# A small language-model tower: repeated columns made by the transposes, epsilon on VectorE, attention lists in another order

## The chip, the cores and the metric

The kernel runs on one core of a Trainium2 chip. The metric is device time in microseconds (us) from start to end of one launch. Engines are named as in the profile: PE is TensorE's matmuls, PEld its weight loads, DVE VectorE, ACT ScalarE, POOL GpSimd, SP SyncE, which here only issues DMAs.

## The reference, cut to what matters

16 sequences of 128 tokens, 2048 rows of D = 192 columns, all float32.

```python
e = word_emb[ids] + pos_emb + type_emb[types]
h = layer_norm(e) * gamma + beta
x = layer_norm(h)                       # first norm, no scale
qkv = x @ w_qkv.T                       # 12 heads of 16 columns
p = softmax(q @ k.T / 4)                # per sequence and head, 128 x 128
h = h + (p @ v) @ w_proj.T + b_proj
x = layer_norm(h)                       # second norm
pc, pu = softmax(x @ Wsc + bsc), softmax(x @ Wsu + bsu)     # two routers of 4 experts
common = ffn(x, expert argmax(pc))      # 192 -> 768 -> 192, gelu
dropped = rank of the row by max(pc) within its expert >= 512
unique = ffn(x, expert argmax(pu))
out = h + common + dropped * unique
```

## The kernel before, in words

One tile is one sequence: 128 rows on the 128 partitions. Every engine has a list of its own; `each_step(body)` calls that list's `body(i)` for i from -9 to 24, and each function in it acts on one tile n if `within(n, NT)`, with NT = 16. Nothing orders the engines but semaphores (`wait_ge` on what a producer counts up with `then_inc`), so the order of the calls in each `body` is the order of work on that engine. These orders are written out by hand.

**Attention, one tile a step.** POOL fetches word rows (`word_rows`), adds positions (`embedding`), computes 1/sqrt(variance + eps) for three norms of three different tiles at once (`roots`: L389 adds eps, L392 is the power), and makes the normalised rows (`first_norm` L400, `second_norm` L411). A row has 192 columns: the array of PE takes 128 at a time, so a transposed row is kept as 128 columns and 64, and the 64 stand twice, to fill the second 128. The kernel makes the second copy where the rows are made: `first_norm` writes columns 0 to 191 and again 128 to 191 into places 192 to 255, and `normalised` on DVE (L796) does the same for attended rows. `transposed` (L1167, L1168) then turns two full 128 x 128 blocks. The second norm's rows need no second copy: their columns 192 to 255 hold ones, of which one makes the router's bias.

PE's list per step: `turn` (L1215) transposes probabilities, three blocks for each of four groups of three heads; `values_of` makes values (L1173), the projection of attended rows (L1306 to L1309) and the router's logits (L1318, L1319); `embedded_t`, `attended_t` and `second_t` transpose rows; `scores` (L1197) is 12 fp32 matmuls in four row groups of the array; `weighted` (L1260) is 12 fp32 matmuls in four column groups; `keys_of`, `queries_of`; `turned_back` (L1285). ACT's: exponentials `exps` (L529), copies `turned` (L538) of transposed probabilities, `attended` (L565), `queries` (L520), `rows_hi` (L547, the high halves in fp16), `second_rows` (L557). DVE's: `maxima` (L829), the low halves `rows_lo` (L763), `keys_out`, `values_out`, `normalised`, `residual`, the norms' statistics, `logits_out` (L816), and in every second step a piece of the experts' weights (`piece_lo` L723).

**Routing and experts.** After the last logits DVE sorts rows into 19 tiles for the first router (TC) and 15 for the second (TU). For each of the 34 tiles POOL gathers rows from `xrows` in DRAM (L467, 256 columns, written by SP at L348 and L349), PE transposes them (`rows_t`), applies the first layer in 30 fp16 matmuls (L1173) and the second (L1429: six fp32 matmuls of 192 columns for the first router; L1425 to L1427: 18 fp16 matmuls for the second), and POOL scatters the result with an addition (L479). `rows_t(t + 1)` stands in PE's list between the second layer of tile t - 2 and the first layer of tile t.

## Time and profile before

| | |
|---|---|
| median of 3 runs (lowest, highest) | 322.0 us (321.62, 322.14) |
| profiled execution | 322.7 us, span 320.9 us |
| PE busy | 259.1 us (81%), 3448 instructions |
| DVE, ACT, POOL busy | 238.0 (74%), 203.5 (63%), 192.9 (60%) |
| mean granted TensorE clock | 0.943 |

The span runs from the first to the last instruction. The ends of matmuls are modelled, so their starts tell the pace. An operation is shown as out<-in: for a matmul, the moving operand, then the stationary one. An fp32 transpose is one instruction in these records.

### The profile page before, as it was taken

To read this page: it belongs to the slowest core of one execution; us is meant where nothing else is said; L and a number is where in the kernel's file an instruction comes from. 1 tells how busy PE (TensorE), PEld (TensorE's weight loads), DVE (VectorE), ACT (ScalarE), POOL (GpSimd) and SP (SyncE) were. 2 spreads that over 40 slices of the span, in tenths; PEclk is the share of its full clock that TensorE was granted. 3 is DMA by queue.
4 is the path that set the end of the run, shared out by engine and by line. 5 is a ranking of instruction groups with operands and counts; after the bars stand their busy time and mean duration, and the time that the engine had idled before them with its cause. 6 is when DMAs were issued, how large, how long until landed. Compare 5 with 4: busy or idle time off the path is not lost.

```text
span 320.9 us, 9979 instructions
## 1 busy us (share of the span) xinstructions
PE 259.1 (81%) x3448; PEld 230.5 (72%) x3448; DVE 238.0 (74%) x661; ACT 203.5 (63%) x603; POOL 192.9 (60%) x208
## 2 busy tenths in 40 slices
PE   0068788999999999986406999998999999999930
PEld 0057667777777777864305999998999999889820
DVE  2577999798989898665584677789888777767620
ACT  1217787979797989892532544555666677887810
POOL 5678557677877565426027155665866767776450
PEclk9999999999999999999555899999999999999995
DMA  4761003413411011112973033332663214441000
GB/s 90 227 270 34 21 26 96 162 43 117 139 45 44 29 32 31 32 33 70 325 298 96 20 60 54 45 54 42 165 158 57 51 36 64 63 71 28 2 1 0
DMA packets 18289, 25.95 MB, mean 81 GB/s; under 512 B 6560, under 2 KB 14464, under 8 KB 18240
## 3 DMA queue, kind: packets, MB, share of 16 engines
q1 hardware_dynamic: 10944, 17.03, 15.9%
q0 software_dynamic: 7296, 8.28, 13.9%
q8 instruction: 29, 0.48, 0.6%
q14 instruction: 20, 0.16, 0.2%
HBM read 19.38 MB, written 7.01 MB: 82 GB/s over the span
## 4 chain that ended last, share of the span: by engine, by line
PE 50%; POOL 12%; DVE 12%; ACT 9%; issue 9%; DMA 3%; DVEq 0%; POOLq 0%; ACTq 0%
PE bank L1173 18%; PE bank L1429 11%; ACT probs L529 7%; POOL xn L400 4%; PE bank L1167 3%; POOL rstd L392 3%; PE bank L1425 2%; POOL h L375 2%; PE bank L1197 2%; PE bank L1426 2%; PE bank L1168 2%; PE bank L1427 2%; DMA h<-in_word,ids_sb 2%; POOL xn L411 2%; PE bank L1215 2%
## 5 line engine op out<-in xcount | busy, mean ns | idle before, releaser
L479 POOL DMA_INDIRECT out<-y,idx_out x34 | 55.5, 1634 | 42.8 <-DVE y L1104 38.2
L623 ACT ACTIVATE stage<-bank,b_sb 128x128 f32<-128x128 f32 x204 | 56.9, 367 | 22.0 <-PE bank L1173 22.0
L1173 PE MATMUL bank<-xg_hi,w 128*128 128x128 f16 x612 | 62.6, 223 | 0.0
L1173 PE MATMUL bank<-xg_lo,w 128*128 128x128 f16 x408 | 60.6, 223 | 0.0
L529 ACT ACTIVATE probs<-bank,negmax 128x128 f32<-128x128 f32 x192 | 53.5, 406 | 5.5 <-DVE negmax L829 5.5
L1173 PEld LDWEIGHTS bank<-xg_hi,w 128*128 128x128 f16 x612 | 53.2, 100 | 0.3
L467 POOL DMA_INDIRECT xg<-xrows,idx_in x34 | 36.9, 1086 | 14.1 <-issue 9.4
L1429 PE MATMUL bank<-e,stage 128*128 x228 | 41.3, 331 | 0.9 <-DVE yb L1097 0.9
L1173 PEld LDWEIGHTS bank<-xg_lo,w 128*128 128x128 f16 x408 | 40.7, 100 | 0.0
L829 DVE TENSOR_REDUCE negmax<-bank 128x3 f32<-128x384 f32 x64 | 34.4, 546 | 5.6 <-PE bank L1197 5.0
L1215 PE MATMUL bank<-ident,probs 128*128 128x128 f32 x192 | 33.6, 286 | 5.8 <-ACT probs L529 5.2
L1429 PEld LDWEIGHTS bank<-e,stage 128*128 128x128 f32 x228 | 36.6, 190 | 1.0 <-issue 1.0
L603 ACT ACTIVATE xg_hi<-bank 128x256 f16<-128x256 f32 x34 | 13.0, 381 | 33.1 <-PE bank L1168 32.9
L389 POOL TENSOR_SCALAR vare<-mv 128x3 f32<-128x3 f32 x22 | 5.7, 260 | 41.0 <-DVE mv L716 40.9
L1215 PEld LDWEIGHTS bank<-ident,probs 128*128 128x128 f32 x192 | 20.3, 143 | 13.4 <-ACT probs L529 13.4
L400 POOL TENSOR_SCALAR xn<-h,mv,rstd 128x192 f32<-128x192 f32 (+1 forms) x30 | 28.0, 940 | 1.6
L538 ACT ACTIVATE probs_t<-bank 128x384 f32<-128x384 f32 x64 | 27.6, 596 | 0.0
L1082 DVE COPY w<-e_w 128x2304 f16 x34 | 25.8, 759 | 2.1 <-issue 2.1
L1167 PE MATMUL bank<-ident,xn 128*128 128x128 f32 x32 | 10.5, 329 | 18.9 <-DVE xn L859 15.6
L1116 DVE SCALAR_TENSOR_TENSOR k_sb<-stage,v_sb 128x768 f16<-128x768 f32 x15 | 14.4, 959 | 14.4 <-ACT v_sb L631 14.4
L1425 PE MATMUL bank<-e,v_sb 128*128 x90 | 22.2, 247 | 1.7 <-DVE yb L1099 1.6
L1426 PE MATMUL bank<-e,v_sb 128*128 x90 | 22.4, 249 | 0.0
(218 smaller groups left out, 718.5 us busy)
## 6 DMA issues: line engine op xcount, KB each, us to landing
w_f<-in_wexp SPq DMA_DIRECT2D x8, 768.0 KB, 4.7
e<-in_wexp SPq DMA_DIRECT2D x4, 576.0 KB, 6.0
out<-h SPq DMA_DIRECT2D x16, 96.0 KB, 1.7
xrows<-xn SPq DMA_DIRECT2D x16, 96.0 KB, 1.9
h<-in_wexp SPq DMA_DIRECT2D x2, 576.0 KB, 7.2
stage<-in_wqkvp SPq DMA_DIRECT2D x2, 448.0 KB, 3.6
b_sb<-in_b SPq DMA_DIRECT2D x1, 768.0 KB, 8.6
probs<-in_wexp SPq DMA_DIRECT2D x1, 576.0 KB, 3.9
```

The source lines that it names most:

```text
L400: pool.tensor_scalar(xn[:, n % 2, to:to + D - lo], h[:, n, lo:], mv[:, at, 1, 0:1], rstd[:, at, 1:2], ALU.subtract, ALU.mult).then_inc(s_x ...
L467: pool.indirect_dma_start(out=xg[:, g % GB, :], out_offset=None, in_=xrows, in_offset=bass.IndirectOffsetOnAxis(ap=idx_in[:, g:g + 1], axi ...
L479: pool.indirect_dma_start(out=out, out_offset=bass.IndirectOffsetOnAxis(ap=idx_out[:, o:o + 1], axis=0), in_=y[:, o % YB, :], in_offset=No ...
L529: ins = act_e.activation(probs[:, r, c, :], bank[:, r, c * P:(c + 1) * P], ACT.Exp, bias=negmax[:, r, c:c + 1], scale=1.0)
L538: act_e.activation(probs_t[:, r, :, :].rearrange("p c k -> p (c k)"), bank[:, r, 0:QC], ACT.Copy).then_inc(s_PTe[r], 1)
L623: ins = act_e.activation(act[:, par, f * P:(f + 1) * P], bank[:, 2 * par + half, (f % 3) * P:(f % 3 + 1) * P], ACT.Gelu, bias=b1_sb[:, ds( ...
L829: dve.tensor_reduce(negmax[:, r, :], bank[:, r, 0:QC].rearrange("p (c k) -> p c k", c=CH), AX, ALU.max, negate=True).then_inc(s_max[r], 1)
L1173: ins = pe.matmul(out_ap, lhs, rhs, start=(n == 0), stop=(n == 4))
L1215: ins = pe.transpose(bank[:, r, c * P:(c + 1) * P], probs[:, r, c, :], ident[:, :])
L1425: pe.matmul(to, ah, wh, start=(c == 0), stop=False)
L1426: pe.matmul(to, ah, wl, start=False, stop=False)
L1429: ins = pe.matmul(to, act[:, 1 - par, c * P:(c + 1) * P], wide(e_2[:, ds(found[o], 1), c * D:(c + 1) * D]), start=(c == 0), stop=(c == FC ...
```

## The change

- `transposed_twice` takes the place of `transposed` for the first norm's rows, attended rows and gathered rows. It transposes columns 0 to 127, then makes columns 128 to 191 twice with two ordinary matmuls against the identity, one into partitions 0 to 63, one into 64 to 127. So `xn`, `xg` and `xrows` are 192 columns wide, `first_norm` and `normalised` write once, SP issues one DMA a tile for `xrows`, and the gather brings 192 columns. `second_t` keeps `transposed`.
- `variances` on DVE adds eps; `vare` has two buffers; `roots` on POOL only takes the power.
- The lists of POOL, ACT, DVE and PE have another order. On PE values, projection and router stand behind the keys, the second norm's transposes ahead of the scores, and only one group of probabilities is turned after the queries of the same step. On DVE `rows_lo` is last, ahead of all four maxima of the next step.
- In the last step DVE copies the transposed probabilities (`turned_last`) instead of ACT; the last tile's second-norm rows get a buffer of their own, and the last two routers write to banks 0 and 1, one behind the other.

The diff, without declarations and counts of semaphores that follow from it:

```diff
@@ line 201
+x2t_last = att[:, :].rearrange("p (a t) -> p a t", a=2)
@@ line 344
         if within(n, NT):
...
-            upto(sp, s_x, 32 * n)
+            upto(sp, s_x, 16 * n)
...
-            sp.dma_start(xrows[ds(n * P, P), D:DX], xn2[:, n % 2, P:D]).then_inc(s_x, 16)
@@ line 383
     def roots(n):
-        upto(pool, s_mv[0], clip(n + 1, NT))
-        upto(pool, s_mv[1], clip(n, NT))
-        upto(pool, s_mv[2], n - LAG + 1)
-        pool.tensor_scalar(vare[:, :], mv[:, n % 2, :, 1], EPS, None, ALU.add).then_inc(s_ve, 1)
...
-        pool.tensor_tensor(rstd[:, n % 2, :], vare[:, :], minus_half[:, :], ALU.pow).then_inc(s_rs, 1)
+        pool.tensor_tensor(rstd[:, n % 2, :], vare[:, n % 2, :], minus_half[:, :], ALU.pow).then_inc(s_rs, 1)
...
-        for lo, to in ((0, 0), (P, D)):
-            pool.tensor_scalar(xn[:, n % 2, to:to + D - lo], h[:, n, lo:], mv[:, at, 1, 0:1], rstd[:, at, 1:2],
-                               ALU.subtract, ALU.mult).then_inc(s_xn, 1)
+        pool.tensor_scalar(xn[:, n % 2, :], h[:, n, :], mv[:, at, 1, 0:1], rstd[:, at, 1:2],
+                           ALU.subtract, ALU.mult).then_inc(s_xn, 1)
@@ line 437
     def body(i):
-        if i < -1:
-            return
-        if within(i + 4, NT + LAG):
-            roots(i + 4)
-        if within(i + 3, NT):
-            first_norm(i + 3)
-        if 3 <= i + 7 < NT:
+        if 6 <= i + 7 < NT:
             word_rows(i + 7)
-        if within(i - 2, NT):
-            second_norm(i - 2)
-        if within(i + 6, NT):
+        if 5 <= i + 6 < NT:
             embedding(i + 6)
+        if 3 <= i + 5 < NT + LAG:
+            roots(i + 5)
+        if 2 <= i + 4 < NT:
+            first_norm(i + 4)
+        if within(i - 1, NT):
+            second_norm(i - 1)
     each_step(body)
@@ line 532
     def turned(n, r):
-        if within(n, NT):
+        if within(n, NT - 1):
@@ line 543
         if within(n, NT + 3):
...
+            upto(act_e, s_Q, clip(n, NT))
@@ line 552
             if n < NT - 2:
...
+            elif n < NT - 1:
+                act_e.wait_ge(s_R, 1)
...
-                act_e.wait_ge(s_R, n - NT + 3)
-            act_e.activation(x2t[:, :, :].rearrange("p a t -> p (a t)"), bank[:, X2_BANK, 0:DX],
+                act_e.wait_ge(s_T, NT + 3)
+            rows = x2t if n < NT - 1 else x2t_last
+            act_e.activation(rows[:, :, :].rearrange("p a t -> p (a t)"), bank[:, X2_BANK, 0:DX],
@@ line 570
     def body(i):
+        turned(i - 2, 0)
+        turned(i - 2, 2)
+        turned(i - 2, 1)
+        turned(i - 2, 3)
+        rows_hi(i)
+        halves_hi(i)
+        second_rows(i - 5)
         exps(i - 1, 0)
         attended(i - 2)
+        exps(i - 1, 2)
+        exps(i - 1, 3)
         exps(i - 1, 1)
-        exps(i - 1, 3)
-        exps(i - 1, 2)
         queries(i)
-        turned(i - 1, 1)
-        turned(i - 1, 0)
-        turned(i - 1, 2)
-        turned(i - 1, 3)
-        halves_hi(i)
-        rows_hi(i + 1)
-        second_rows(i - 4)
     each_step(body)
@@ line 715
+    def variances(n):
+        if within(n, NT + LAG):
+            upto(dve, s_mv[0], clip(n + 1, NT))
+            upto(dve, s_mv[1], clip(n, NT))
+            upto(dve, s_mv[2], n - LAG + 1)
+            upto(dve, s_rs, n - 1)
+            dve.tensor_scalar(vare[:, n % 2, :], mv[:, n % 2, :, 1], EPS, None, ALU.add).then_inc(s_ve, 1)
@@ line 791
-            for h0, at in ((0, 0), (P // HD, D)):
-                g = HEADS - h0
-                dve.tensor_tensor(att[:, at:at + g * HD].rearrange("p (h e) -> p h e", h=g),
-                                  o[:, h0:HEADS, 0:HD], rden[:, h0:HEADS, :].broadcast_to([P, g, HD]),
-                                  ALU.mult).then_inc(s_att, 1)
+            dve.tensor_tensor(att[:, 0:D].rearrange("p (h e) -> p h e", h=HEADS), o[:, :, 0:HD],
+                              rden[:, :, :].broadcast_to([P, HEADS, HD]), ALU.mult).then_inc(s_att, 1)
@@ line 829
+    def turned_last(r):
+        dve.wait_ge(s_PT[r], NT)
+        dve.wait_ge(s_O, NT - 1)
+        dve.tensor_copy(probs_t[:, r, :, :].rearrange("p c k -> p (c k)"), bank[:, r, 0:QC]).then_inc(s_PTe[r], 1)
@@ line 855
     def first_rows():
...
-        for lo, to in ((0, 0), (P, D)):
-            dve.tensor_scalar(xn[:, 0, to:to + D - lo], h[:, 0, lo:], mv[:, 1, 1, 0:1], rstd[:, 1, 1:2],
-                              ALU.subtract, ALU.mult).then_inc(s_xn, 1)
+        dve.tensor_scalar(xn[:, 0, :], h[:, 0, :], mv[:, 1, 1, 0:1], rstd[:, 1, 1:2],
+                          ALU.subtract, ALU.mult).then_inc(s_xn, 1)
     def body(i):
+        if i == NT:
+            for r in (0, 2, 1, 3):
+                turned_last(r)
+        maxima(i, 0)
+        maxima(i, 2)
+        variances(i + 3)
         if i == -2:
             first_rows()
-        bn_aggr(2, i - 3, (i - 3 + LAG) % 2, s_xn2, i - 3 - 1)
-        maxima(i, 3)
-        if i <= NT:
-            logits_out(i - 5)
-        maxima(i, 2)
-        values_out(i)
-        keys_out(i + 1)
-        normalised(i - 1)
-        type_rows(i + 4)
-        scaled(i + 3)
-        halves_lo(i)
-        embedded(i + 3)
-        stats_of_e(i + 4)
-        stats_of_h(i + 3)
-        residual(i - 2)
         if i == NT + 2:
             last_second_norm()
-        if i >= NT:
+            logits_out(NT - 3)
+        maxima(i, 3)
+        scaled(i + 3)
+        maxima(i, 1)
+        type_rows(i + 4)
+        keys_out(i + 1)
+        values_out(i + 1)
+        residual(i - 2)
+        embedded(i + 3)
+        normalised(i - 1)
+        halves_lo(i)
+        stats_of_e(i + 4)
+        stats_of_h2(i - 2)
+        stats_of_h(i + 3)
+        bn_aggr(2, i - 2, (i - 2 + LAG) % 2, s_xn2, i - 3)
+        bn_aggr(0, i + 4, (i + 4) % 2, s_rs, i + 3)
+        if i != NT + 1:
             logits_out(i - 4)
-        bn_aggr(1, i + 3, (i + 3 + 1) % 2, s_xn, 2 * (i + 3 - 1))
-        stats_of_h2(i - 2)
-        bn_aggr(0, i + 4, (i + 4) % 2, s_rs, i + 4 - 1)
+        bn_aggr(1, i + 3, (i + 4) % 2, s_xn, (i + 2))
         if i == -2:
             split_lo(0, 2 * QW)
             split_mix(0, 2 * QW)
-        maxima(i + 1, 0)
         rows_lo(i + 2)
-        maxima(i + 1, 1)
         if i == -2:
             split_lo(2 * QW, AC)
             split_mix(2 * QW, AC)
@@ line 1167
+    def transposed_twice(b, at, rows):
+        pe.transpose(bank[:, b, at:at + P], rows[:, 0:P], ident[:, :])
+        for half in (slice(0, D2), slice(D2, P)):
+            ins = pe.matmul(bank[half, b, at + P:at + DX], rows[:, P:D], ident[:, :], start=True, stop=True)
+        return ins
@@ line 1218
     def embedded_t(n, first):
         if within(n, NT + 3):
-            if first:
+            if first or n < 3:
...
             if within(n, NT):
-                pe.wait_ge(s_xn, 2 * n + 2)
-                ins = transposed(T_BANK, 0, xn[:, n % 2, :])
+                pe.wait_ge(s_xn, n + 1)
+                ins = transposed_twice(T_BANK, 0, xn[:, n % 2, :])
@@ line 1285
+    def router(n, at):
+        pe.wait_ge(s_x2t, n + 1)
+        rows = x2t if n < NT - 1 else x2t_last
+        pe.matmul(at, rows[:, 0, :], wr_sb[:, 0, :], start=True, stop=False)
+        return pe.matmul(at, rows[:, 1, :], wr_sb[:, 1, :], start=False, stop=True)
...
         if within(m, NT + 5):
...
-            upto(pe, s_lg, m - 5)
+            upto(pe, s_lg, min(m - 5, NT - 2))
@@ line 1310
                 if m - 3 == NT - 1:
...
-            if within(m - 5, NT):
+            if within(m - 5, NT - 2):
                 if m == 5:
...
-                pe.wait_ge(s_x2t, m - 4)
-                at = bank[:, V_BANK, QC:QC + 2 * E]
-                pe.matmul(at, x2t[:, 0, :], wr_sb[:, 0, :], start=True, stop=False)
-                ins = pe.matmul(at, x2t[:, 1, :], wr_sb[:, 1, :], start=False, stop=True)
-            ins.then_inc(s_VY if m < NT + 2 else s_R, 1)
+                ins = router(m - 5, bank[:, V_BANK, QC:QC + 2 * E])
+            if m < NT + 3:
+                ins.then_inc(s_VY if m < NT + 2 else s_R, 1)
+            if m == NT + 4:
+                router(NT - 2, bank[:, 0, 0:2 * E]).then_inc(s_R, 1)
+                router(NT - 1, bank[:, 1, 0:2 * E]).then_inc(s_R, 1)
     def body(i):
+        turn(i - 1, 2)
+        turn(i - 1, 1)
         turn(i - 1, 3)
-        turn(i - 1, 2)
-        values_of(i)
-        embedded_t(i + 1, True)
-        attended_t(i - 2, False)
+        attended_t(i - 2, True)
+        embedded_t(i + 1, False)
+        second_t(i - 4)
         scores(i)
-        second_t(i - 4)
         weighted(i - 1)
         keys_of(i + 1)
-        turn(i, 0)
+        values_of(i + 1)
         turned_back(i - 1)
         queries_of(i + 1)
-        turn(i, 1)
+        turn(i, 0)
     each_step(body)
@@ line 1370
-        ins = transposed(4, 0, xg[:, t % GB, :])
+        ins = transposed_twice(4, 0, xg[:, t % GB, :])
```

## Rows read from the trace of the kernel before

**Rows 1.** Busy time by stretch: us, then each engine's busy us (instructions); clock, DMA, GB/s.
```profile
30.40:137.60 107.20, 98.14 (x1435) 81.11 (x1434) 94.20 (x295) 91.23 (x285) 71.06 (x87) 1.00 0.20 62
...
170.50:303.50 133.00, 130.96 (x1703) 125.83 (x1704) 101.47 (x224) 84.96 (x254) 85.50 (x63) 0.97 0.34 63
```
**Rows 2.** Chain of work, 228 to 262 us: start, us, what (with count).
```profile
231.56 2.01 PE bank L1429 x12
233.56 0.11 PE bank L1167
233.67 0.11 PE bank L1168
233.78 1.67 PE bank L1173 x30
235.46 2.01 PE bank L1429 x12
```
**Rows 3.** Timeline of PE, four stretches: start, us, engine, line, operation, count, [idle before].
```profile
30.41 0.95 PE L1197 MATMUL bank<-k_sb,q_sb 32*128 32x128 f32 x24
...
77.67 0.33 PE L1167 MATMUL bank<-ident,xn 128*128 128x128 f32 x1
77.84 0.27 PE L1168 MATMUL bank<-ident,xn 128*128 128x128 f32 x1
78.04 0.86 PE L1260 MATMUL bank<-probs_t,v_sb 128*32 128x128 f32 x24
78.97 0.23 PE L1173 MATMUL bank<-t_hi,w_hi 128*128 128x128 f16 x1
...
80.76 1.07 PE L1215 MATMUL bank<-ident,probs 128*128 128x128 f32 x6
82.06 0.55 PE L1215 MATMUL bank<-ident,probs 128*128 128x128 f32 x3 [0.22 <-ACT probs L529]
...
137.56 0.95 PE L1197 MATMUL bank<-k_sb,q_sb 32*128 32x128 f32 x24
```
**Rows 4.** Who waited for whom, 30 to 150 us: total, times, longest.
```profile
PE bank L1167 <- POOL xn L411: 1.9, 4, 0.7
```
**Rows 5.** Timeline of one attention step.
```profile
107.74 0.95 PE L1197 MATMUL bank<-k_sb,q_sb 32*128 32x128 f32 x24
...
107.85 0.69 ACT L547 ACTIVATE t_hi<-bank 128x512 f16<-128x512 f32 x1
...
108.71 0.56 DVE L829 TENSOR_REDUCE negmax<-bank 128x3 f32<-128x384 f32 x1 [0.52 <-PE bank L1197]
...
109.18 0.68 DVE L763 SCALAR_TENSOR_TENSOR t_lo<-bank,t_hi 128x512 f16<-128x512 f32 x1
...
113.00 1.74 ACT L538 ACTIVATE probs_t<-bank 128x384 f32<-128x384 f32 x4
113.00 0.55 PE L1215 MATMUL bank<-ident,probs 128*128 128x128 f32 x3 [0.22 <-ACT probs L529]
...
113.50 0.98 DVE L723 SCALAR_TENSOR_TENSOR e_w<-w_f,masked 128x768 f16<-128x768 f32 x1
```
**Rows 6.** Groups by line and shape: count, busy us, mean ns, idle before.
```profile
L400 POOL TENSOR_SCALAR xn<-h,mv,rstd 128x64 f32<-128x64 f32 x15 | 11.9, 794 | 0.0
...
L716 DVE BATCH_NORM_AGGREGATE mv<-stats 128x2 f32<-128x6 f32 x48 | 7.8, 171 | 0.5
...
L389 POOL TENSOR_SCALAR vare<-mv 128x3 f32<-128x3 f32 x22 | 5.7, 260 | 41.0 <-DVE mv L716 40.9
...
L796 DVE TENSOR_TENSOR att<-bank,rden 128x64 f32<-128x64 f32 x16 | 3.4, 214 | 0.0
```
**Rows 7.** Timeline, 150 to 156.5 us.
```profile
152.35 0.38 ACT L557 ACTIVATE x2t<-bank 128x256 f32<-128x256 f32 x1 [3.38 <-PE bank L1168]
...
155.99 0.17 DVE L816 COPY logits<-bank 128x8 f32<-128x8 f32 x1 [1.91 <-PE bank L1319]
```

More of the change, by code:

```diff
@@ L131, in build @@
         mv = sb("mv", [P, 2, 3, 2], F32)
-        vare = sb("vare", [P, 3], F32)
+        vare = sb("vare", [P, 2, 3], F32)
         rstd = sb("rstd", [P, 2, 3], F32)
-        xn = sb("xn", [P, 2, DX], F32)
+        xn = sb("xn", [P, 2, D], F32)
         att = sb("att", [P, DX], F32)
@@ L147, in build @@
         h2 = sb("h2", [P, 2, D], F32)
-        xg = sb("xg", [P, GB, DX], F32)
+        xg = sb("xg", [P, GB, D], F32)
         xg_hi = sb("xg_hi", [P, 2, DX], F16)
@@ L408, in second_norm @@
                 upto(pool, s_X2, n - 1)
-                upto(pool, s_x, 32 * (n - 1))
+                upto(pool, s_x, 16 * (n - 1))
                 at = (n + LAG) % 2
@@ L457, in _ @@
                                scale_c.unsqueeze(2).broadcast_to([P, NT, TC]), ALU.mult).then_inc(s_pperm, 1)
-            pool.wait_ge(s_x, 32 * NT)
+            pool.wait_ge(s_x, 16 * NT)
             pool.wait_ge(s_out0, 16 * NT)
@@ L815, in logits_out @@
                         dve.wait_ge(s_R, n - NT + 4)
-                    dve.tensor_copy(wide(logits[:, ds(n, 1), :]),
-                                    bank[:, V_BANK, QC:QC + 2 * E]).then_inc(s_lg, 1)
+                    at = bank[:, V_BANK, QC:QC + 2 * E] if n < NT - 2 else bank[:, n - NT + 2, 0:2 * E]
+                    dve.tensor_copy(wide(logits[:, ds(n, 1), :]), at).then_inc(s_lg, 1)
             def halves_lo(i):
@@ L845, in last_second_norm @@
                 dve.wait_ge(s_X2, n - 1)
-                dve.wait_ge(s_x, 32 * (n - 1))
+                dve.wait_ge(s_x, 16 * (n - 1))
                 dve.wait_ge(s_xn2, n)
@@ L1235, in attended_t @@
                         upto(pe, s_Tlo, n + 3)
-                    pe.wait_ge(s_att, 2 * (n + 1))
-                    ins = transposed(T_BANK, DX, att[:, :])
+                    pe.wait_ge(s_att, n + 1)
+                    ins = transposed_twice(T_BANK, DX, att[:, :])
                     if not first or n + 3 >= NT:
@@ L1245, in second_t @@
                     upto(pe, s_x2t, n)
-                    pe.wait_ge(s_att, 2 * clip(n + 3, NT))
+                    pe.wait_ge(s_att, clip(n + 3, NT))
                     ins = transposed(X2_BANK, 0, xn2[:, n % 2, :])
@@ L1479 @@
                                    kind="ExternalInput").ap())
-    args.append(nc.dram_tensor("xrows", (N, DX), mb.dt.float32).ap())
+    args.append(nc.dram_tensor("xrows", (N, D), mb.dt.float32).ap())
     out = nc.dram_tensor("out_0", (N, D), mb.dt.float32, kind="ExternalOutput").ap()
```

## Prediction

> **What bounds the kernel now.** I read the page first, then busy time by stretch, then the chain of waits inside the last stretch, then TensorE's order of work, and only then who waits for whom. Two stretches make up three quarters of the span [rows 1]. From 30.4 to 137.6 us the attention steps run: TensorE is busy 98.14 of 107.20 us, VectorE 94.20, ScalarE 91.23, GpSimd 71.06, so three engines are close to full together. From 170.5 to 303.5 us the 34 expert tiles run, and TensorE is busy 130.96 of 133.00 us. The reader is to see in the chain of that stretch [rows 2] that nothing but TensorE stands in it: 12 instructions of the second layer, two transposes at 0.11 us each, 30 of the first layer, and again. From 231.56 + 2.01 = 233.57 to 233.78 there are 0.21 us, and these are the two transposes. Whatever is added to them is paid in full.
>
> In the attention steps TensorE has a little room. Scores start at 30.41 and at 137.56 us [rows 3], 14 steps apart: 7.65 us a step. In the step shown, the transposes of probabilities that start at 80.76 us wait for ScalarE's exponentials, and the last three start at 82.06 us: 1.30 us for what takes 6 x 0.11 = 0.66 us, so 0.64 us a step are waiting. GpSimd's second norm was the last to arrive four times, 1.9 us in all [rows 4].
>
> **The transposes that repeat columns (the largest term).** Before, `transposed` is two instructions 0.11 us apart [rows 2]. After, `transposed_twice` is one transpose of 128 columns and two ordinary fp32 matmuls whose output goes to one half of the partitions each. An ordinary fp32 matmul is two instructions in these records: the second layer has six matmuls and 12 instructions [rows 2]. So one instruction of 0.11 goes and four come, and the array has to be split in two column halves and put together again. No row shows such halves. The nearest rows are scores and the weighted sum, which split the array in four [rows 3]. Entering costs: the weighted sum, four groups wide, follows its transpose of 77.84 at 78.04, 0.20 us where 0.11 is usual: 0.09 us. From the start of the weighted sum to the next instruction it is 0.93 us (78.04 to 78.97) for 12 matmuls in four column groups, the way out included: 0.078 us a matmul.
>
> What do the two matmuls take? If the time is one of issue, 2 x 0.078 = 0.16 us. If it is one of the column groups, two groups instead of four take double: 0.31 us. If the halves don't overlap at all, it is 4 x 0.11 = 0.45 us, and with a way out of 0.06 (the first transpose after scores is 0.17 us ahead of the next, 77.67 to 77.84, not 0.11) 0.51 us. Less the 0.11 removed, plus 0.09 for entering, the additions are 0.14, 0.29 and 0.49 us. The lower bound cannot be below nothing, as four instructions replace one on an engine without gaps. I take 0.28, near the middle one, because the weighted sum is the same form of instruction (column groups, all 128 rows). Expert tiles: 34 x 0.28 = +9.5 us, bounds 34 x 0.14 = 4.8 and 34 x 0.49 = 16.7 us.
>
> The row shows that a change of the array's split costs about 0.09 us on the way in [rows 3]. The Trainium skill says in "TensorEngine Tiling (Array Packing)", Tiling Modes, that changing the tiling mode (not just the tile) drains TensorE; by that rule, the trace agrees, and no more than these 0.09 is to be added. The same page (Restrictions and Gotchas) says that column tiling excludes transpose mode for fp32 input, which is why ordinary matmuls stand here. The page "TensorE: Matmul & The Clock Gate" calls transpose mode 4x faster for fp32 in its table of terms; the rows give 2x (two instructions against one). As an estimate by the page, two overlapping halves would take 4 x 0.11 = 0.45 us and the tiles 34 x 0.49 = 16.7 us.
>
> **The same in the attention steps.** Each step has two such groups (normalised rows and attended rows) and keeps the plain one for the second norm's rows: +0.56 us of TensorE's work. The second norm's transposes leave the place between scores and the weighted sum [rows 3] and so save one way out and in, 0.15 us. Work before is 7.65 - 0.64 = about 7.0 us, after 7.0 + 0.56 - 0.15 = 7.4 us.
>
> **Lists in another order.** Values, projection and router move from behind the last probabilities' transposes to behind the keys. In the step shown by [rows 5], counted from the start of scores at 107.74: the first maxima start at +0.97 (108.71), the last three transposes at +5.26 (113.00), and ScalarE's four copies end at +7.00 (113.00 + 1.74). Those dependences stay. After: two groups of transposes from +5.26 (0.38 + 0.33), then twice 0.50 for rows, 0.22 for the second norm's, 0.09 for entering scores: the next scores at 5.26 + 0.71 + 1.00 + 0.22 + 0.09 = +7.28. That would be shorter than 7.65. But VectorE now has the low halves of the rows (0.68 us [rows 5]) ahead of the first maxima. The rows are ready at 5.97 + 1.00 + 0.3 = +7.27, ScalarE's high halves take 0.69 less the overlap seen, some 0.6, the low halves the same: +8.5, while the first maxima are due at 7.28 + 0.97 = +8.25. So 7.5 us in an even step. In an odd one VectorE also has its 0.98 us of expert weights and would be late by up to 0.5 us more: 8.0. Bounds: 7.2 us (ScalarE and VectorE are at 85 and 88% of 7.65 on average, 6.5 and 6.7) and 8.0. I take 7.65, no change; the bounds are 14 x (-0.45) = -6.3 and 14 x 0.35 = +4.9 us.
>
> **GpSimd and VectorE.** GpSimd loses 22 epsilon additions of 0.26 us and 15 second pieces of 0.79 us [rows 6]; VectorE gets the 22 and loses 16 second pieces of attended rows of 0.21 us. On VectorE the addition costs about 0.17 us (what its aggregation of the same few columns takes [rows 6]), so 22 x 0.17 = 3.7 against 16 x 0.21 = 3.4 us: even. GpSimd's gain of 1.05 us a step is hidden where TensorE waits for ScalarE, except for the 1.9 us of [rows 4], which I count inside the 7.65. If that cover goes, it is worth those 1.9 us. SyncE issues one DMA instead of two for each tile of rows, 16 fewer; nothing on the path waits for them. The gather brings 192 columns instead of 256; the chain of the tiles holds no gather [rows 2]: nothing taken.
>
> **The start and the end of attention.** Before the first steps GpSimd's normalised rows come earlier by 0.79 + 0.26 us each [rows 6], but TensorE pays two to four larger groups of 0.28 us or more, and I cannot see which of them is late. Sum -0.5 us, bounds -2 and +1.5. At the end VectorE takes the last four copies from ScalarE (1.74 us in ScalarE's step [rows 5]) as each becomes ready; the two last routers follow each other without a copy of logits between. Before, the last-but-one copy of the second norm's rows starts at 152.35 and the last logits end at 155.99 + 0.17 = 156.16 [rows 7]. I count -0.7 for the copies, -0.6 for the routers, +0.3 for the larger group: -1.0 us, bounds -2.5 and +0.5.
>
> **Sum.** -0.5 + 0 - 1.0 + 9.5 = +8.0 us. The profiled execution took 322.7 us (320.9 of span and 1.8 around it): 330.7. The median of the runs is 0.7 below the profiled one: 330.0 us, 2.5% slower. Own range, with the term of the tiles from 6 to 12 and attention +-3: 325 to 335.
>
> **Rivals.**
> Faster: the halves are as cheap as issue allows (0.14) and the new order lets the attention steps fall to 7.2 us. For it: 0.64 us of waiting a step, and values no longer between the last transposes and scores. Against it: VectorE's low halves ahead of maxima, and TensorE's work, which is then 7.0 + 0.28 - 0.15 = 7.1 us with no gap left. 4.8 - 6.3 - 0.5 - 1.0 = -3.0: 319.0 us. It decides from where attention gives more than 0.34 us a step against the tiles' 4.8. Chance 0.20.
> The halves don't overlap, or each of their four instructions takes twice a transpose's time: 16.7 in the tiles; the steps become 7.0 + 0.98 - 0.15 = 7.8 us, +2.1; less 1.5: +17.3, 339.3 us. Against both: 0.078 us a matmul in the weighted sum. The 4x of the Trainium skill's page "TensorE: Matmul & The Clock Gate" would be the second of them; the rows' 2x speaks against it. Chance 0.14.
> The new order loses: VectorE's list becomes the bound at 8.0 us a step, +4.9 beside my other terms: 334.9 us. For it: VectorE at 88%. Chance 0.12.
> The tiles' cost and attention's gain cancel (4.8 against -3.3 - 1.5): 322.0 us. Chance 0.08, of it 0.05 within 0.2%, 0.02 faster, 0.01 slower.
> My forecast 0.46.
>
> **How the numbers follow.** A measurement of this kernel can tell about 0.2% from no change (the three runs span 0.16%). Faster 0.20 + 0.02 = 0.22, same 0.05, slower 0.46 + 0.14 + 0.12 + 0.01 = 0.73. The range of 8 in 10 reaches down to 320 and up to 338: it leaves out most of the first rival and the upper half of the second.
>
> **What would show it.** In the expert tiles' chain, the gap between second and first layer grows from 0.21 to about 0.5 us; at 0.35 the first rival's price holds, at 0.7 the second's. The tile period near 235 us grows from 3.90 (231.56 to 235.46 [rows 2]) to 4.2. Steps between scores near 7.65 us. GpSimd's busy time falls by some 17 us and changes little else. It would be wrong if the gap grows by less than 0.2 us, if steps fall under 7.4 us, or if TensorE isn't the chain of the tiles.

## The result, and the profile after

The changed kernel took 336.55 us (median; 335.46 to 336.72) against 322.07 us (321.62 to 322.23): ratio 1.0438, interval 1.0418 to 1.0458. It is slower, as forecast, by 14.5 us where I forecast 8; 336.55 lies above my own range of 325 to 335 and inside the wider one of 320 to 338. The profiled execution took 335.46 us with a span of 333.7 us, 12.8 us longer than before; that it lies 1.1 us below its own median I can't explain, so the parts below are of the spans.

The page of the kernel after: GpSimd's busy time fell from 192.9 to 178.6 us, and the chain is still TensorE's.

```profile
span 333.7 us, 10343 instructions
...
PE 276.5 (83%) x3646; PEld 237.4 (71%) x3646; DVE 238.3 (71%) x670; ACT 202.7 (61%) x599; POOL 178.6 (54%) x171
...
PE 71%; DVE 9%; ACT 7%; issue 4%; DMA 3%; POOL 2%; DVEq 0%; POOLq 0%; ACTq 0%
```

The chain of waits of the kernel after, inside the expert tiles (start, us, what):

```profile
234.53 2.01 PE bank L1455 x12
236.54 0.11 PE bank L1183
236.65 0.37 PE bank L1185 x4
237.01 1.78 PE bank L1191 x30
238.79 2.01 PE bank L1455 x12
```

The gap between second and first layer was 0.21 us [rows 2] and is 0.11 + 0.37 = 0.48, and the period went from 3.90 to 4.26 us, +0.36. The gap alone grew by 0.27; the other 0.10 seem to be in the first layer's piece, 1.67 before and 1.78 now. That is how the chain is cut (its steps lie at modelled ends). The starts in TensorE's timeline of the kernel after tell it better:

```profile
244.90 0.27 PE L1183 MATMUL bank<-ident,xg 128*128 128x128 f32 x1
245.11 0.44 PE L1185 MATMUL bank<-ident,xg 128*64 128x128 f32 x4
245.48 0.28 PE L1191 MATMUL bank<-xg_hi,w 128*128 128x128 f16 x2
...
247.16 2.17 PE L1455 MATMUL bank<-e,stage 128*128 x12
```

From transpose to halves 0.21 us where 0.11 is usual, so 0.10 for the way into the split; the four instructions of the halves with the way out 0.37; the first layer 1.68 as before. 0.10 + 0.37 less the transpose's 0.11 is the +0.36.

How the four instructions lie inside the 0.37 us is seen in two narrow windows of the same timeline, one that ends at 245.20 and one that begins at 245.44:

```profile
245.11 0.33 PE L1185 MATMUL bank<-ident,xg 128*64 128x128 f32 x2
...
245.27 0.28 PE L1185 MATMUL bank<-ident,xg 128*64 128x128 f32 x2
```

Two instructions start 7 ns apart, the other two 0.16 us later, again 7 ns apart, and the next matmul 0.21 us after those; 31 of the 34 tiles show this pattern. Instructions that share the same columns of the array start 0.11 us apart (tiles_plain and tiles_extra_half below), so each pair must be one instruction of either half: the halves run side by side, in two rounds (a round is what starts together). The record doesn't name the half, so this is read from the starts.

TensorE's order of work after, in one attention step (start, us, engine, line, operation, count, idle before):

```profile
92.25 0.95 PE L1215 MATMUL bank<-k_sb,q_sb 32*128 32x128 f32 x24
...
98.16 0.27 PE L1183 MATMUL bank<-ident,att 128*128 128x128 f32 x1
98.36 0.44 PE L1185 MATMUL bank<-ident,att 128*64 128x128 f32 x4
98.73 0.33 PE L1183 MATMUL bank<-ident,xn 128*128 128x128 f32 x1
98.99 0.44 PE L1185 MATMUL bank<-ident,xn 128*64 128x128 f32 x4
99.36 0.33 PE L1178 MATMUL bank<-ident,xn 128*128 128x128 f32 x1
...
99.73 0.50 PE L1215 MATMUL bank<-k_sb,q_sb 32*128 32x128 f32 x8
```

From 92.25 to 99.73 there are 7.48 us, and between 54.84 and 129.65 us every step is that long, with no wait of TensorE. It is the bound here now. The steps just before take longer (8.53 and 7.85 us), so the mean of the 14 is 7.55. A group with halves takes 0.57 (98.16 to 98.73) and 0.63 us, the plain one 0.37.

The timeline of the kernel after, behind the last step, with ScalarE, VectorE and one row of TensorE:

```profile
143.30 0.38 ACT L541 ACTIVATE t_hi<-bank 128x256 f16<-128x256 f32 x1 [1.45 <-PE bank L1185]
...
143.66 0.38 ACT L554 ACTIVATE x2t<-bank 128x256 f32<-128x256 f32 x1
143.72 0.42 DVE L769 SCALAR_TENSOR_TENSOR t_lo<-bank,t_hi 128x256 f16<-128x256 f32 x1 [1.45 <-ACT t_hi L541]
144.06 1.94 DVE L839 COPY probs_t<-bank 128x384 f32<-128x384 f32 x4
...
146.31 0.86 PE L1278 MATMUL bank<-probs_t,v_sb 128*32 128x128 f32 x24 [2.69 <-DVE probs_t L839]
```

VectorE starts the four copies only behind the low half of the attended rows; ScalarE is idle by 144.04. TensorE waits 2.69 us. And busy time by stretch (bounds, length, busy us of PE, PEld, DVE, ACT, POOL with instructions; granted clock, DMA share, GB/s) shows what stands behind the wait:

```profile
142.00:146.00 4.00, 1.62 (x13) 1.05 (x13) 2.52 (x8) 0.74 (x2) 0.00 (x0) 1.00 0.03 8
146.00:150.00 4.00, 3.12 (x37) 2.54 (x37) 0.92 (x4) 0.49 (x1) 1.88 (x2) 0.68 0.00 1
150.00:154.00 4.00, 2.89 (x14) 1.59 (x14) 1.56 (x8) 0.77 (x2) 1.47 (x2) 0.50 0.14 48
178.00:182.00 4.00, 4.00 (x48) 3.45 (x47) 2.21 (x5) 2.04 (x7) 2.06 (x2) 0.56 0.19 50
```

The lower clock isn't new: in the kernel before it was 0.63 from 150 to 154 us, 0.50 after that, and 0.96 again from 178 to 182. By the granted clock it lasts from 151.0 to 178.3 us there, and from 147.4 to 181.6 us in the kernel after.

Where the 12.8 us of span went, by starts on TensorE:

| part | before | after | difference |
|---|---|---|---|
| start to the scores of step 1 | 30.41 | 31.04 | +0.63 |
| 14 attention steps | 107.15 | 105.69 | -1.46 |
| last scores to last weighted sum | 7.10 | 9.58 | +2.48 |
| from there to the first gathered rows | 25.84 | 27.09 | +1.25 |
| expert tiles and the way out | 150.4 | 160.3 | +9.9 |

### The profile page after: what moved, and what is told of

It reads as the page before. It is cut to its first block, busy times and chain, and to the rows that moved or that the text cites. A ratio compares the mean times of both kernels' runs of the same rounds, so it can differ in the third digit from the quotient of the medians.

```text
span 333.7 us, 10343 instructions
## 1 busy us (share of the span) xinstructions
PE 276.5 (83%) x3646; PEld 237.4 (71%) x3646; DVE 238.3 (71%) x670; ACT 202.7 (61%) x599; POOL 178.6 (54%) x171
## 3 DMA queue, kind: packets, MB, share of 16 engines
q1 hardware_dynamic: 8640, 16.50, 14.3%
q0 software_dynamic: 7296, 7.17, 12.8%
## 4 chain that ended last, share of the span: by engine, by line
PE 71%; DVE 9%; ACT 7%; issue 4%; DMA 3%; POOL 2%; DVEq 0%; POOLq 0%; ACTq 0%
PE bank L1191 23%; PE bank L1455 11%; PE bank L1185 7%; PE bank L1233 5%; ACT probs L522 5%; PE bank L1183 3%; PE bank L1215 3%; PE bank L1278 3%; PE bank L1452 2%; PE bank L1451 2%; PE bank L1453 2%; DMA h<-in_word,ids_sb 2%; PE bank L1303 1%; PE bank L1333 1%; PE bank L1415 1%
## 5 line engine op out<-in xcount | busy, mean ns | idle before, releaser
L472 POOL DMA_INDIRECT out<-y,idx_out x34 | 57.4, 1690 | 49.2 <-DVE y L1115 44.6
L522 ACT ACTIVATE probs<-bank,negmax 128x128 f32<-128x128 f32 x192 | 53.1, 405 | 12.2 <-DVE negmax L832 11.8
L388 POOL TENSOR_TENSOR rstd<-vare,minus_half 128x3 f32<-128x3 f32 x22 | 19.5, 886 | 64.8 <-DVE vare L722 64.8
L1191 PEld LDWEIGHTS bank<-xg_hi,w 128*128 128x128 f16 x612 | 51.0, 99 | 4.1 <-issue 4.1
L460 POOL DMA_INDIRECT xg<-xrows,idx_in x34 | 38.4, 1130 | 14.0 <-issue 9.4
L832 DVE TENSOR_REDUCE negmax<-bank 128x3 f32<-128x384 f32 x64 | 33.3, 551 | 0.4 <-PE bank L1215 0.4
L1233 PE MATMUL bank<-ident,probs 128*128 128x128 f32 x192 | 26.4, 279 | 3.1 <-ACT probs L522 3.1
L531 ACT ACTIVATE probs_t<-bank 128x384 f32<-128x384 f32 x60 | 26.0, 607 | 0.0
L769 DVE SCALAR_TENSOR_TENSOR t_lo<-bank,t_hi 128x512 f16<-128x512 f32 (+1 forms) x19 | 11.5, 606 | 15.7 <-ACT t_hi L541 15.7
L1453 PE MATMUL bank<-e,k_sb 128*128 x90 | 22.2, 246 | 0.0
```

Of the source, the lines that this page charges most:

```text
L460: pool.indirect_dma_start(out=xg[:, g % GB, :], out_offset=None, in_=xrows, in_offset=bass.IndirectOffsetOnAxis(ap=idx_in[:, g:g + 1], axi ...
L472: pool.indirect_dma_start(out=out, out_offset=bass.IndirectOffsetOnAxis(ap=idx_out[:, o:o + 1], axis=0), in_=y[:, o % YB, :], in_offset=No ...
L522: ins = act_e.activation(probs[:, r, c, :], bank[:, r, c * P:(c + 1) * P], ACT.Exp, bias=negmax[:, r, c:c + 1], scale=1.0)
L531: act_e.activation(probs_t[:, r, :, :].rearrange("p c k -> p (c k)"), bank[:, r, 0:QC], ACT.Copy).then_inc(s_PTe[r], 1)
L832: dve.tensor_reduce(negmax[:, r, :], bank[:, r, 0:QC].rearrange("p (c k) -> p c k", c=CH), AX, ALU.max, negate=True).then_inc(s_max[r], 1)
L1191: ins = pe.matmul(out_ap, lhs, rhs, start=(n == 0), stop=(n == 4))
```

## Experiments

The kernel before had medians of 321.92 to 322.25 us beside the runs below, so medians of different sessions are comparable to about 0.3 us. My theory was the table: the tiles' halves +9.8, the late copies and the clock at the end, the keys' copy at the start, and lists that by themselves make the steps shorter. The rival after the result: the new lists, not the halves, are what costs.

**1. tiles_twice.** The kernel before, with only the gathered rows in halves (and 192 columns of rows in DRAM).

```diff
-        ins = transposed(4, 0, xg[:, t % GB, :])
+        ins = transposed_twice(4, 0, xg[:, t % GB, :])
```

> The kernel before, with only the gathered rows of the expert tiles turned by a transpose and two half matmuls (rows of 192 columns in DRAM). Theory: TensorE pays it in full where it is the bound, so about 332 us (+9.9, as the last stretch grew from the kernel before to the kernel after), tile period 3.90 to 4.26 us. Rival: the last stretch grew for another reason (state left by the attention part, the clock); then under 327 us.

Measured 332.07 against 322.25 us, ratio 1.0319 (1.0294 to 1.0344): +9.8. Its tiles have the period of the kernel after, 4.26 us. This edit alone is two thirds of the loss, and nothing else of the change alters the tiles.

**2. tiles_plain.** The kernel before, the second transpose of the gathered rows as an ordinary fp32 matmul of 128 columns, without a split of the array.

```diff
+            def transposed_plain(b, at, rows):
+                pe.transpose(bank[:, b, at:at + P], rows[:, 0:P], ident[:, :])
+                return pe.matmul(bank[:, b, at + P:at + DX], rows[:, P:DX], ident[:, :], start=True, stop=True)
...
-                ins = transposed(4, 0, xg[:, t % GB, :])
+                ins = transposed_plain(4, 0, xg[:, t % GB, :])
```

> The kernel before, with the second transpose of each expert tile made an ordinary fp32 matmul over all 128 columns, the array not split. Theory: one instruction of 0.11 us more a tile, period 3.90 to 4.01, +3.7 us, 325.8 us; the rest of the halves' price (0.36 a tile) is then the split. Rival: an ordinary fp32 matmul takes four times a transpose (0.44 us), +0.33 a tile, 332 us, and the split costs nothing.

325.17 us, ratio 1.0108 (1.0089 to 1.0127), +2.9. The chain of waits of this kernel in the tiles:

```profile
233.77 0.11 PE bank L1172
233.88 0.22 PE bank L1173 x2
```

The matmul is two instructions of 0.11 us, so +0.11 a tile. Of the 0.36 us in the kernel after, the other 0.25 belong to the split: 0.10 on the way in, 0.05 as the first round lasts 0.16 and not 0.11, and 0.10 on the way out (0.21 from the second round to the next matmul).

**3. tiles_extra_half.** As 1, with the first half made a second time.

```diff
-    for half in (slice(0, D2), slice(D2, P)):
+    for half in (slice(0, D2), slice(D2, P), slice(0, D2)):
```

> The kernel before, with the expert tiles' rows turned by halves, and the first of the two half matmuls made a second time (six instructions instead of four). Theory: a half is two instructions of 0.11 us, the other half overlaps but the array takes instructions in order, so a third half adds about half of what the first two take, 0.11 to 0.14 us a tile: 34 x 0.12 = 4 us over 332.1, 336 us. Rival: the halves don't overlap and each adds 0.22 us: 7.5 us, 339.6. Second rival: nearly all of the 0.36 is the split and the way back, a half adds 0.07 or less: 334.5.

339.38 us, ratio 1.0539 (1.051 to 1.0568). The rival's time hit, my theory's missed. The chain of waits of this kernel, and its timeline in windows that end at 240.60, 240.70, 240.80 and 241.07:

```profile
235.96 0.11 PE bank L1171
236.07 0.58 PE bank L1173 x6
```

```profile
240.48 0.33 PE L1173 MATMUL bank<-ident,xg 128*64 128x128 f32 x2
240.48 0.44 PE L1173 MATMUL bank<-ident,xg 128*64 128x128 f32 x4
240.48 0.54 PE L1173 MATMUL bank<-ident,xg 128*64 128x128 f32 x5
240.48 0.65 PE L1173 MATMUL bank<-ident,xg 128*64 128x128 f32 x6
```

A third half adds 0.58 - 0.37 = 0.21 us, as much as a whole ordinary matmul of 128 columns (0.22). That does not show that halves hide nothing of each other, though its time is the rival's: the first four instructions start in two pairs as before, and only the fifth and the sixth come singly, 0.10 and 0.21 us behind the second pair. The third half goes into the columns of the first and has no partner to run beside. Two halves one behind the other would take, as an estimate from these numbers, 2 x 0.21 us and the way out of 0.10, 0.52 us; the pair takes 0.37. The Trainium skill gives "Up to 2×" for a dimension of 64 or less ("TensorEngine Tiling (Array Packing)", Theoretical Speedup); two rounds in place of four agree with it. But running side by side saves 0.15 us (0.52 less 0.37), and the split costs 0.25.

**4. tiles_quarters.** As 1, with four matmuls of 32 columns in the four column groups.

```diff
-    for half in (slice(0, D2), slice(D2, P)):
-        ins = pe.matmul(bank[half, b, at + P:at + DX], rows[:, P:D], ident[:, :], start=True, stop=True)
+    for q in range(4):
+        c0 = P + q % 2 * 32
+        ins = pe.matmul(bank[32 * q:32 * q + 32, b, at + P:at + DX], rows[:, c0:c0 + 32], ident[:, :],
+                        start=True, stop=True)
```

> The kernel before, with the repeated 64 columns of the expert tiles made by four matmuls of 32 columns in four column groups (eight instructions) instead of two of 64. Measured so far: two halves take 0.37 us, a third adds 0.21, so a half hardly overlaps another. Theory: the weighted sum's rate, 0.078 us a matmul, belongs to the split in four, so four quarters take 0.31 to 0.35 us, the same as two halves or less: 330 to 332 us. Rival: what makes a matmul last is its 128 moving columns in two instructions, whatever the group: four quarters take 0.8 us, 34 x 0.43 = 14.6 over 332: 346 us.

331.45 us, ratio 1.0295 (1.0273 to 1.0317). The theory hit. The chain of waits, and the timeline in windows that end at 237.30 and 237.38:

```profile
237.18 0.11 PE bank L1171
237.28 0.35 PE bank L1174 x8
```

```profile
237.22 0.32 PE L1174 MATMUL bank<-ident,xg 128*32 128x128 f32 x4
237.22 0.42 PE L1174 MATMUL bank<-ident,xg 128*32 128x128 f32 x8
```

Eight instructions take 0.35 us where four of 64 columns take 0.37: four start together and four more 0.13 us later, two rounds again. What costs time is the number of rounds and the way in and out, not the number of matmuls. The weighted sum [rows 3] is built the same way. Its timeline in the kernel before, in windows that end at 78.10 and 78.20:

```profile
78.04 0.32 PE L1260 MATMUL bank<-probs_t,v_sb 128*32 128x128 f32 x4
78.04 0.43 PE L1260 MATMUL bank<-probs_t,v_sb 128*32 128x128 f32 x8
```

It goes on so for six rounds, 0.11 to 0.13 us apart, with 0.36 us from the last to the next instruction. My 0.078 us a matmul was an average over these rounds and one way out.

**5. lists_only.** The kernel after with full transposes and repeated columns as before; the lists, the epsilon on VectorE and the last copies on VectorE stay. The diff shows normalised rows; attended and gathered rows are changed back in the same way.

```diff
-    ins = transposed_twice(T_BANK, ...)
+    ins = transposed(T_BANK, ...)
...
+    for lo, to in ((0, 0), (P, D)):
+        pool.tensor_scalar(xn[:, n % 2, to:to + D - lo], h[:, n, lo:], ...)
```

> The kernel after, with every repeated column written by VectorE and GpSimd and turned by a full transpose as before; the new lists, epsilon on VectorE and the last step's copies stay. Theory: TensorE is the bound of the new step at 7.48 us, two larger groups of 0.36 go, and ScalarE or VectorE binds next at 7.0 to 7.2: 14 x 0.45 less than before's 7.65, plus 3.8 for the longer end: 318 to 320 us, faster than before. Rival: GpSimd's second pieces or VectorE bind at 7.5 or more: 323 to 326 us.

321.67 us, ratio 0.9985 (0.9969 to 1.0002). TensorE's timeline of this kernel, the scores of two steps:

```profile
97.43 0.95 PE L1221 MATMUL bank<-k_sb,q_sb 32*128 32x128 f32 x24 [0.34 <-ACT probs_t L533]
...
111.74 0.95 PE L1221 MATMUL bank<-k_sb,q_sb 32*128 32x128 f32 x24 [0.34 <-ACT probs_t L533]
```

Two steps are 14.31 us apart, and the mean of 14 is 7.24: the lists save 0.41 us a step, 5.8 us, and ScalarE's copies are what comes last. Start (+1.4) and end (+3.4, from 133.16 to 169.51 against 32.94) take most of it back in the profile. So the rival that the lists cost is out for the steps; at the two ends this kernel does lose, but its end still holds VectorE's late copies (run 7).

**6. attention_twice.** The kernel before, in its old order, with halves in the steps alone (and GpSimd and VectorE writing these rows once).

```diff
-        ins = transposed(T_BANK, ...)
+        ins = transposed_twice(T_BANK, ...)
```

> The kernel before with its old lists, and only normalised and attended rows turned by the halves. Theory: both groups lie between the last probabilities' transposes and scores, a loop that is not shortened here, so each step gets 0.72 us longer: 8.3 us a step, +9, 331 us. Rival: TensorE's wait of 0.64 us a step and GpSimd's shorter work absorb it: 7.7 us a step, 323 us.

328.69 us, ratio 1.021 (1.0181 to 1.0239). Scores at 61.82, 70.02, 78.21, 86.40: 8.19 us a step, +0.54 over the mean of 7.65; the mean of all 14 is 8.07, +0.42. Of the 0.72 us that the two groups add, the old order hid a quarter to two fifths. 8.19 without the new lists and 7.48 with them: the order is worth 0.7 us in these even steps once the halves are there, and 0.5 in the mean of 14 (8.07 and 7.55).

**7. act_last.** The kernel after, ScalarE makes the last four copies as before.

```diff
-                if within(n, NT - 1):
+                if within(n, NT):
                     act_e.wait_ge(s_PT[r], n + 1)
...
-                if i == NT:
-                    for r in (0, 2, 1, 3):
-                        turned_last(r)
```

> The kernel after, with the last tile's four copies of transposed probabilities made by ScalarE again. Theory: in the kernel after TensorE waited 2.69 us for VectorE's copies, which stood behind the low halves of the last attended rows, while ScalarE had nothing to do; ScalarE begins two of them at once, so the wait falls to about 0.3 us: -2.4, 334.1 us. Rival: ScalarE's list puts them behind the last exponentials and the end is no shorter (336.5 us).

330.49 us, ratio to before 1.0262 (1.0231 to 1.0294): 6.1 us less than the kernel after, where I expected 2.4. TensorE's timeline, and busy time by stretch:

```profile
143.55 0.27 PE L1176 MATMUL bank<-ident,xn 128*128 128x128 f32 x1
143.88 0.86 PE L1275 MATMUL bank<-probs_t,v_sb 128*32 128x128 f32 x24
...
169.14 0.48 PE L1180 MATMUL bank<-ident,xg 128*128 128x128 f32 x1 [3.86 <-DMA xg<-xrows,idx_in]
```

```profile
146.00:150.00 4.00, 2.07 (x17) 1.27 (x16) 2.36 (x10) 0.74 (x2) 1.75 (x3) 1.00 0.15 49
150.00:154.00 4.00, 2.25 (x14) 1.96 (x13) 1.00 (x6) 0.77 (x2) 1.56 (x2) 0.70 0.56 154
178.00:182.00 4.00, 4.00 (x54) 3.61 (x52) 3.17 (x9) 1.81 (x7) 0.00 (x0) 1.00 0.02 4
```

The wait is gone (-2.4), the way to the gathered rows is 25.26 us and not 27.09 (-1.8), and the tiles are 1.1 us shorter: 5.3 of span. The clock stays at 1.00 where it was 0.68. Is that the cause?

**8. busy_wait.** The kernel after, with 40 fp16 matmuls that nobody reads in TensorE's list where it waits. The wait itself stays.

```diff
+                if n == NT - 1:
+                    pe.wait_ge(s_q, NT)
+                    pe.wait_ge(s_OT, n)
+                    for m in range(40):
+                        pe.matmul(bank[:, Q_BANK, 0:P], ones[:, :], before[:, :], start=True, stop=True)
```

> The kernel after, with 40 fp16 matmuls of no use in TensorE's list where it waits 2.69 us for VectorE's last copies; the wait itself stays. ScalarE's copies gave 6.1 us where the wait explains 2.4. Theory: the rest is TensorE's clock, which fell to the lower level behind that wait and did not come back until after the first expert tiles; kept busy, the weighted sum starts as late as before but the stretch from there to the tiles is 1.5 to 2.5 us shorter: 334.3 us. Rival: the clock is the same and the 40 matmuls cost or change nothing: 336.5 us.

333.42 us, ratio 1.036 (1.0334 to 1.0386): 3.1 less than the kernel after in the medians, 1.8 in the profiled executions. Timeline of TensorE, and busy time by stretch:

```profile
143.67 2.40 PE L1274 MATMUL bank<-before,ones 128*128 128x128 f16 x40
146.53 0.86 PE L1283 MATMUL bank<-probs_t,v_sb 128*32 128x128 f32 x24 [0.46 <-issue]
```

```profile
142.00:146.00 4.00, 3.88 (x53) 3.44 (x53) 2.43 (x8) 0.80 (x3) 0.00 (x0) 1.00 0.08 24
146.00:150.00 4.00, 2.73 (x44) 2.15 (x42) 1.72 (x8) 0.49 (x1) 1.89 (x2) 1.00 0.07 24
150.00:154.00 4.00, 2.88 (x18) 1.91 (x14) 1.58 (x7) 0.74 (x2) 2.11 (x3) 0.69 0.15 49
```

The weighted sum is even 0.2 us later than after (146.31), and still the first gathered rows come at 172.03 and not at 173.40. With TensorE kept busy, the granted clock is 1.00 from 146 to 150 us. By stretches, 1.6 us come back between the weighted sum and the gathered rows and 0.4 in the tiles. So the wait brings the clock down earlier, and that costs 1.8 us of span, a third of act_last's 5.3; the wait itself is half of it, and some 0.9 us I can't place (by the medians the clock is 3.1 of 6.1). The clock falls in this kernel too, only later: 0.69 from 150 to 154 us.

**9. keys_first.** The kernel after; ahead of the first step VectorE copies keys and values before it makes the type rows.

```diff
-                type_rows(i + 4)
-                keys_out(i + 1)
-                values_out(i + 1)
+                if i == -1:
+                    keys_out(i + 1)
+                    values_out(i + 1)
+                type_rows(i + 4)
+                ...
```

> The kernel after, with VectorE's copies of the first keys and values ahead of the type rows of the third tile in step -1 alone. Theory: in the kernel after VectorE stood 3 us before the type rows, which wait for GpSimd, with the keys' copy behind them, and TensorE waited 1.8 us for that copy; both go, so 1.2 to 1.8 us less: 335.0 us. Rival: GpSimd's rows are late anyway and the start is the same (336.5 us).

335.15 us, ratio 1.0399 (1.0368 to 1.043), 1.4 us less than after. The first scores start at 22.02 and not at 23.78, the second at 30.28 and not at 31.04. That the start is shorter is shown; that the whole is, is not. The next step takes 7.79 us where it took 7.42, so the last weighted sum comes only 0.4 us earlier (145.93), the gathered rows 0.4 us later (173.80), and the profiled execution took 335.80 us. The interval of the ratio overlaps that of the kernel after (1.0418 to 1.0458).

**10. eps_on_pool.** The kernel after, the epsilon added by GpSimd.

```diff
-                variances(i + 3)
...
+                pool.tensor_scalar(vare[:, n % 2, :], mv[:, n % 2, :, 1], EPS, None, ALU.add).then_inc(s_ve, 1)
```

> The kernel after, with epsilon added on GpSimd again, ahead of its power, and nothing of it on VectorE. Theory: in the step of 7.48 us only TensorE is the bound, so the steps stay at 7.48; at the start and the end the chain gets 0.1 us longer in three or four places: 336.5 to 337 us. Rival: VectorE, relieved of 0.17 us a step, or GpSimd moves the step by more than 0.1 us: 335 or 338 us.

335.99 us, ratio 1.044 (1.0412 to 1.0468). Most steps take 7.49 us, three of the last ten 7.77 or 7.78, which the median doesn't show. No difference in time that can be told.

**11. best.** lists_only, act_last and keys_first together.

> The new lists with full transposes and repeated columns written as before (as in the run of the lists alone), the last copies on ScalarE, and the first keys ahead of the type rows. Theory: 321.7 - 2.5 for the end - 1.3 for the start = 317.9 us, faster than before by 1.3%. Rival: one of the two doesn't come and it is 319 to 320.5.

315.58 us, ratio 0.9798 (0.9775 to 0.982): 2.0% faster than the kernel before, and 2.3 us better than I expected from the sum, in which the end was 2.5. With the 6.1 that act_last had gained, lists_only's 321.67 gives 315.6 by itself, so nothing here shows a gain by the first keys. Steps take 7.24 us (31.24 to 132.54), the last weighted sum starts at 139.51, and the gathered rows at 164.75 (170.50 before).

**12. best_warm.** best, with 36 fp16 matmuls that nobody reads ahead of the first gathered rows, so that the tiles begin at the upper clock.

```diff
+            for m in range(36):
+                pe.matmul(bank[:, 0, 0:P], ones[:, :], before[:, :], start=True, stop=True)
```

> The kernel of the run best, with 36 fp16 matmuls of no use on TensorE ahead of the first gathered rows, where it waits 4 us for them. Theory: the first expert tile's 30 matmuls then run at the clock's upper level instead of the lower: their 3.3 us become 1.7, and the following transposes and counts halve too: 1.5 to 2.5 us less than best, 313.5 us. Rival: the clock does not rise in that time, or falls again in the waits between the first two tiles: 315.6.

315.82 us, ratio 0.9815 (0.9798 to 0.9833): no gain over best that can be measured. Timeline of TensorE:

```profile
160.92 3.53 PE L1411 MATMUL bank<-before,ones 128*128 128x128 f16 x36 [0.43 <-DVE idx_in L1047]
...
169.78 0.63 PE L1424 MATMUL bank<-above,ones 128*128 128x60 f16 x16 [1.06 <-DVE above L1082]
```

The first tile did run at the upper clock, but a faster TensorE then waited for VectorE. In best the same matmuls start at 170.61 and wait for nothing. How much of the gain that takes back stays open.

## Why the prediction was right, and where its steps were not

**Tiles (+9.5 forecast, +9.9 measured).** Right: where the chain holds only TensorE, each added round is paid in full. The term was 0.28 us a tile and measured 0.36, which is 34 x 0.36 = 12.2 us. The way in was right (0.10, forecast 0.09). The pair was 0.37 where I had 0.31: the thought behind it, that the halves run side by side and each lasts as long as a matmul in its group of the weighted sum, was right in kind. But an average over six rounds carries only a third of their way out, and two rounds pay theirs whole: 0.16 + 0.11 and 0.10 out. Wrong: "Whatever is added to them is paid in full", for the tiles as a whole. In the kernel before TensorE waited once for VectorE behind tile 13 (period 4.98 us), which the kernel after doesn't (4.38):

```profile
PE bank L1429 <- DVE yb L1097: 0.9, 1, 0.9
```

In the last twelve tiles its period went up and down between 3.38 and 3.71 us, while after it is nearly always 3.74 or 3.75. These two take back 2.0 of the 2.3 us that lie between 12.2 and 9.9. So a term too small by 0.08 and a cover that I had put at nothing met at nearly the measured sum: that 9.5 is so close to 9.9 is luck.

**Attention steps (0 forecast, -1.5 measured).** TensorE's work of 7.4 us a step was right (7.48 where no step waits; the mean of the 14 is 7.55), and TensorE became the bound. VectorE's low halves, which I had late in odd steps (8.0), never delayed a step. The step that failed is the middle value of 7.65: the lists were worth more than I took. They save 0.41 us without halves (7.65 to 7.24) and 0.5 with them (8.07 to 7.55).

**End (-1.0 forecast, +3.7 measured).** This is the step that failed most. "VectorE takes the last four copies from ScalarE as each becomes ready": I priced the copies and not the queue in front of them. VectorE waits in its order for the low half, which waits for ScalarE's high half, which waits for the attended rows' transposes. Those come behind the last probabilities' transposes, so every copy stood behind all of them. That is 2.48 us up to the weighted sum; the next 1.25 us and 0.4 of the tiles go with the lower clock that begins earlier (busy_wait gave back 1.6 and 0.4), for which the prediction had no term at all. How the -0.7 for the copies and the -0.6 for the routers were worked out the prediction doesn't say, and no run took the routers by themselves.

**Start (-0.5 forecast, +0.6 measured).** Inside the bounds. The keys' copy stood behind the type rows on VectorE; keys_first starts the second scores 0.8 us earlier, of which 0.4 are left at the last weighted sum.

**Epsilon, GpSimd, SyncE (nothing).** The epsilon is as forecast (eps_on_pool). GpSimd lost 14.3 us of busy time (I said 17); that this and SyncE's fewer DMAs change nothing was not tested by itself.

The sum of +8.0 against +12.8 of span is thus +0.4 in the tiles, -1.5 in the steps, +4.7 at the end and +1.1 at the start: most of what is missing is the end.

Of the rivals, "the new order loses" had a true part at both ends and was wrong for the steps. The halves that don't overlap were wrong: they run in two rounds, and the 0.49 us a tile of that rival did not come. A single transpose whose operand reads 64 columns twice would need no halves; this was not tried. Neither was a fourth half, which by the rounds should cost next to nothing beside the third.

## What to carry to other kernels

In a split array count rounds, not matmuls, and price the way in and out by themselves: two rounds took 0.37 us in halves and 0.35 in quarters, way out included. An average over a long group (0.078 us a matmul) hides both. When a copy moves to a second engine, read what that engine's list holds ahead of it, and what those entries wait for. Here an idle gap of TensorE cost its length and then a lower clock that began earlier, so count both, or leave the work on the engine that is free. And when every added piece seems to be paid in full, look through the whole stretch for waits that it may fill.

## What the hardware showed that I had not expected

- Column halves of 64 in fp32 run side by side (starts 7 ns apart, two rounds in 0.27 us), and so do quarters of 32. But the split costs 0.25 us in all (0.10 in, 0.05 in the first round, 0.10 out), so the pair is dearer than one ordinary matmul of 128 columns (+0.36 against +0.11 us a tile).
- Without a partner a half costs 0.21 us, as much as that whole matmul (0.22).
- An ordinary fp32 matmul costs twice a transpose (0.22 against 0.11 us), not the four times of the Trainium skill's "TensorE: Matmul & The Clock Gate" (its table of terms).
- Behind one wait of 2.69 us TensorE's granted clock was 0.68, then 0.50 (the lower level, 1.2 GHz), and in the first tiles still 0.56 from 178 to 182 us; with the wait filled by useless matmuls it was 1.00 for four microseconds more and 0.90 from 178 to 182. The kernel before, without that wait, fell to the lower level too, some four microseconds later.
